# A graph network's near-edge stage: message sums through bf16 parts and turns back, with a deeper software pipeline

## What was changed

- The sums are made the other way round: the messages, split into three bf16 parts (`high`, `mid`, `low`, whose sum stands for the float32 message), are the weights, and the one-hot matrix, now bf16, is the moving operand, 512 columns at a time; two tiles fill the two halves of a bank's partitions. The result is turned: 64 features by 512 nodes.
- ScalarE copies these sums to SBUF (`copy_sums`), TensorE turns them back with eight transposes per group (`flip`, banks 6 and 7), and VectorE adds from there.
- The parts are made by ScalarE (`high`, `mid`) and VectorE (`leave`, `low`).
- The sums use banks 4 and 5 alone, one buffer instead of two.
- The turned ends have four SBUF buffers instead of two.
- Half of the turns of the sources, transposes before, become products with the identity.
- The steps are spread: what a part reads was made by TensorE in the preceding step or earlier; the deepest offset goes from -3 to -12. VectorE's parts are interleaved one by one.

```diff
--- before.py
+++ after.py
@@ -758,15 +758,19 @@
         self.ids = bufs("ids", [P, G], dt=INT32)
         self.source = bufs("source", [P, G, D])
         self.to_edge = bufs("to_edge", [P, WK, G * P], 2)
-        self.to_node = bufs("to_node", [P, G, SPAN], 2)
-        self.endsT, self.hid = bufs("endsT", [P, G * P], 2), bufs("hid", [P, G * P], 2)
-        self.msgs = bufs("msgs", [P, G, D], 2)
+        self.to_node = bufs("to_node", [P, G, SPAN], 2, BF16)
+        self.endsT, self.hid = bufs("endsT", [P, G * P]), bufs("hid", [P, G * P], 2)
+        self.msgs, self.left = bufs("msgs", [P, G, D], 2), bufs("left", [P, G, D], 2)
+        self.parts = bufs("parts", [P, 3, G, D], 2, BF16)
+        self.sumsT = bufs("sumsT", [P, G // 2, SPAN], 2)
         self.rel_in, self.window_in, self.source_in = (
             slots.sems(f"near_{n}", ESLOTS) for n in ("rel_in", "window_in", "source_in"))
         (self.ids_ready, self.to_edge_ready, self.to_node_ready, self.found, self.turned, self.endsT_ready, self.hid_done,
-         self.hid_ready, self.mlp_done, self.msgs_ready, self.summed, self.agg_ready, self.waited) = (
+         self.hid_ready, self.mlp_done, self.msgs_ready, self.summed, self.agg_ready, self.waited, self.high_ready, self.left_ready, self.mid_ready, self.low_ready,
+         self.sumsT_ready, self.flipped) = (
             slots.sem(f"near_{n}") for n in ("ids_ready", "to_edge_ready", "to_node_ready", "found", "turned", "endsT_ready",
-                                             "hid_done", "hid_ready", "mlp_done", "msgs_ready", "summed", "agg_ready", "waited"))
+                                             "hid_done", "hid_ready", "mlp_done", "msgs_ready", "summed", "agg_ready", "waited", "high_ready",
+                                             "left_ready", "mid_ready", "low_ready", "sumsT_ready", "flipped"))
 
 
 def near_sync(nc, sp, c, tabs, t):
@@ -810,43 +814,57 @@
         nc.vector.tensor_copy(t.ids[s][:], c["edge_i"][:, 0, bass.ds(ESLOTS * k + s, 1), :].rearrange("p a j -> p (a j)")
                               ).then_inc(t.ids_ready, 1)
 
-    def to_edge(s, k):
-        dve.wait_ge(t.rel_in[s], 16 * (k + 1))
-        if has(s, k, 2, ESLOTS):
-            dve.wait_ge(t.found, count(s, k, 2, ESLOTS))
-        for w in range(WK):
-            nc.vector.tensor_scalar(t.to_edge[s % 2][:, w, :], t.rel[s][:], c["in_window"][:, w:w + 1], None,
-                                    ALU.is_equal).then_inc(t.to_edge_ready, 1)
-
-    def to_node(s, k):
-        if has(s, k, 2, ESLOTS):
+    def to_edge(s, k, w):
+        if w == 0:
+            dve.wait_ge(t.rel_in[s], 16 * (k + 1))
+            if has(s, k, 2, ESLOTS):
+                dve.wait_ge(t.found, count(s, k, 2, ESLOTS))
+        nc.vector.tensor_scalar(t.to_edge[s % 2][:, w, :], t.rel[s][:], c["in_window"][:, w:w + 1], None,
+                                ALU.is_equal).then_inc(t.to_edge_ready, 1)
+
+    def to_node(s, k, pair):
+        if pair == 0 and has(s, k, 2, ESLOTS):
             dve.wait_ge(t.summed, 2 * count(s, k, 2, ESLOTS))
-        for j in range(G):
+        for j in (pair, pair + 1):
             nc.vector.tensor_scalar(t.to_node[s % 2][:, j, :], c["in_span"][:],
                                     c["rel_col"][:, bass.ds(ESLOTS * k + s, 1), j:j + 1].rearrange("p a j -> p (a j)"), None,
                                     ALU.is_equal).then_inc(t.to_node_ready, 1)
 
     def bias(s, k):
         dve.wait_ge(t.mlp_done, count(s, k, 0, ESLOTS))
-        if has(s, k, 2, ESLOTS):
-            dve.wait_ge(t.summed, 2 * count(s, k, 2, ESLOTS))
         nc.vector.tensor_tensor(t.msgs[s % 2][:], bank[3][:, 0:G * D].rearrange("p (j d) -> p j d", d=D),
                                 c["mb2_row"][:, :].unsqueeze(1).to_broadcast([P, G, D]), ALU.add).then_inc(t.msgs_ready, 1)
 
-    def add(s, k):
-        _, at = nc.values_load_multi_w_load_instructions(
+    def leave(s, k):
+        dve.wait_ge(t.high_ready, count(s, k, 0, ESLOTS))
+        nc.vector.tensor_tensor(t.left[s % 2][:], t.msgs[s % 2][:], t.parts[s % 2][:, 0], ALU.subtract).then_inc(t.left_ready, 1)
+
+    def low(s, k):
+        dve.wait_ge(t.mid_ready, count(s, k, 0, ESLOTS))
+        nc.vector.tensor_tensor(t.parts[s % 2][:, 2], t.left[s % 2][:], t.parts[s % 2][:, 1], ALU.subtract).then_inc(t.low_ready, 1)
+
+    places = {}
+
+    def place(s, k):
+        places[s] = nc.values_load_multi_w_load_instructions(
             c["at_i"][0:1, bass.ds((ESLOTS * k + s) * G, G)], engines=(mybir.EngineType.DVE,), min_val=0,
-            max_val=LAST_AT * D, skip_runtime_bounds_check_because=CLAMPED)
-        for j in range(G):
-            if j % 2 == 0:
-                dve.wait_ge(t.summed, 2 * count(s, k, 1, ESLOTS) + j // 2 + 1)
-            if j > 0 or has(s, k, 1, ESLOTS):
-                dve.wait_ge(t.agg_ready, G * count(s, k, 1, ESLOTS) + j)
-            here = c["agg"][:, bass.ds(at[j], AB * D)]
-            nc.vector.tensor_tensor(here, bank[4 + 2 * (s % 2) + j // 2][:, j % 2 * AB * D:(j % 2 + 1) * AB * D], here,
-                                    ALU.add).then_inc(t.agg_ready, 1)
-
-    rounds_of_blocks(dve, [(0, ids), (0, to_edge), (-3, add), (-2, bias), (-2, to_node)], ESLOTS, GROUPS)
+            max_val=LAST_AT * D, skip_runtime_bounds_check_because=CLAMPED)[1]
+
+    def add(s, k, j):
+        if j % 2 == 0:
+            dve.wait_ge(t.flipped, 2 * count(s, k, 1, ESLOTS) + j // 2 + 1)
+        if j > 0 or has(s, k, 1, ESLOTS):
+            dve.wait_ge(t.agg_ready, G * count(s, k, 1, ESLOTS) + j)
+        here = c["agg"][:, bass.ds(places[s][j], AB * D)].rearrange("p (b d) -> p b d", d=D)
+        sums = bank[6 + j // 2][:].rearrange("p (b h d) -> p b h d", h=2, d=D)[:, :, j % 2, :]
+        nc.vector.tensor_tensor(here, sums, here, ALU.add).then_inc(t.agg_ready, 1)
+
+    def of(part, i):
+        return lambda s, k: part(s, k, i)
+
+    rounds_of_blocks(dve, [(-12, place), (-12, of(add, 0)), (-8, bias), (-12, of(add, 1)), (-8, of(to_node, 0)),
+                           (-12, of(add, 2)), (-8, leave), (-12, of(add, 3)), (-8, of(to_node, 2)), (0, ids), (-8, low),
+                           (-2, of(to_edge, 0)), (-2, of(to_edge, 1)), (-2, of(to_edge, 2))], ESLOTS, GROUPS)
 
 
 def near_scalar(nc, act, c, t):
@@ -855,9 +873,9 @@
     def copy_ends(s, k):
         act.wait_ge(t.turned, count(s, k, 0, ESLOTS))
         act.wait_ge(t.found, count(s, k, 0, ESLOTS))
-        if has(s, k, 2, ESLOTS):
-            act.wait_ge(t.hid_done, count(s, k, 2, ESLOTS))
-        nc.scalar.copy(t.endsT[s % 2][:], bank[s % 2][:]).then_inc(t.endsT_ready, 1)
+        if has(s, k, ESLOTS, ESLOTS):
+            act.wait_ge(t.hid_done, count(s, k, ESLOTS, ESLOTS))
+        nc.scalar.copy(t.endsT[s][:], bank[s % 2][:]).then_inc(t.endsT_ready, 1)
 
     def relu(s, k):
         act.wait_ge(t.hid_done, count(s, k, 0, ESLOTS))
@@ -865,7 +883,24 @@
             act.wait_ge(t.mlp_done, count(s, k, 2, ESLOTS))
         nc.scalar.activation(t.hid[s % 2][:], bank[2][:], ACT.Relu, bias=c["mb1_col"][:, 0:1]).then_inc(t.hid_ready, 1)
 
-    rounds_of_blocks(act, [(-2, relu), (-1, copy_ends)], ESLOTS, GROUPS)
+    def high(s, k):
+        act.wait_ge(t.msgs_ready, count(s, k, 0, ESLOTS))
+        if has(s, k, 2, ESLOTS):
+            act.wait_ge(t.summed, 2 * count(s, k, 2, ESLOTS))
+        nc.scalar.copy(t.parts[s % 2][:, 0], t.msgs[s % 2][:]).then_inc(t.high_ready, 1)
+
+    def mid(s, k):
+        act.wait_ge(t.left_ready, count(s, k, 0, ESLOTS))
+        nc.scalar.copy(t.parts[s % 2][:, 1], t.left[s % 2][:]).then_inc(t.mid_ready, 1)
+
+    def copy_sums(s, k):
+        for pair in range(G // 2):
+            act.wait_ge(t.summed, 2 * count(s, k, 1, ESLOTS) + pair + 1)
+            if has(s, k, 2, ESLOTS):
+                act.wait_ge(t.flipped, 2 * count(s, k, 2, ESLOTS))
+            nc.scalar.copy(t.sumsT[s % 2][:, pair, :], bank[4 + pair][:]).then_inc(t.sumsT_ready, 1)
+
+    rounds_of_blocks(act, [(-6, relu), (-8, high), (-10, copy_sums), (-4, copy_ends), (-8, mid)], ESLOTS, GROUPS)
 
 
 def near_tensor(nc, pe, c, t):
@@ -889,18 +924,16 @@
         if has(s, k, 2, ESLOTS):
             pe.wait_ge(t.endsT_ready, count(s, k, 2, ESLOTS))
         for j in range(G):
-            if j % 2:
-                last = nc.tensor.transpose(bank[s % 2][0:D, j * P:(j + 1) * P], t.source[s][:, j, :], c["ident"][:])
-            else:
-                last = nc.tensor.matmul(bank[s % 2][D:2 * D, j * P:(j + 1) * P], t.source[s][:, j, :], c["ident"][:],
-                                        start=True, stop=True)
+            half = D - j % 2 * D
+            last = nc.tensor.matmul(bank[s % 2][half:half + D, j * P:(j + 1) * P], t.source[s][:, j, :], c["ident"][:],
+                                    start=True, stop=True)
         last.then_inc(t.turned, 1)
 
     def hidden(s, k):
         pe.wait_ge(t.endsT_ready, count(s, k, 0, ESLOTS))
         if has(s, k, 1, ESLOTS):
```

(36 more changed lines are left out.)

## The computation

```python
idx_i = edge_index[1]
idx_j = edge_index[0]
x_i = x[idx_i]                       # the edge's own (target) node, sorted
x_j = x[idx_j]                       # the other end, anywhere
msgs = relu(concatenate([x_i, x_j], axis=-1) @ mW1 + mb1) @ mW2 + mb2   # 128 -> 128 -> 64
agg = jax.ops.segment_sum(msgs, idx_i, num_segments=x.shape[0])
out = relu(concatenate([x, agg], axis=-1) @ uW1 + ub1) @ uW2 + ub2
```

## The kernel as it stood

| | before |
|---|---|
| median of 3 runs | 2766.14 us (2765.93 to 2768.13) |
| profiled execution, its own time | 2766.31 us |
| span of its profile | 2764.2 us |
| mean granted TensorE clock | 0.717 of full speed |
| TensorE busy | 1849.4 us (67%) |
| VectorE busy | 1620.4 us (59%) |
| ScalarE busy | 772.1 us (28%) |
| GpSimd busy | 1735.1 us (63%) |

### Its profile

The page is one execution under the profiler, slowest core; times in us unless marked ns, Lnnn a source line. Parts: engine busy times, 40 slices in busy tenths (PEclk is TensorE's granted clock), DMA queues, the critical chain, the costliest instruction groups (busy, mean ns, idle before and its releaser), DMA issues. The chain is left out here.

```text
span 2764.2 us, 53759 instructions
## 1 busy us (share of the span) xinstructions
PE 1849.4 (67%) x14634; PEld 1632.2 (59%) x14634; DVE 1620.4 (59%) x5295; ACT 772.1 (28%) x2750; POOL 1735.1 (63%) x1398
## 2 busy tenths in 40 slices
PE   5877555555555555555553001999999999997998
PEld 3547455555444445555543000888888888886776
DVE  6967555555555555555555297556565656563554
ACT  3763222222222222222222032111111111111665
POOL 3767888888888888888888644444444444541222
PEclk9995555555555555555555555999999999998999
DMA  3766444444444444444442165333333333322664
GB/s 121 249 223 165 87 86 86 89 91 88 89 86 86 86 85 86 86 87 91 89 86 23 34 200 184 93 81 81 81 80 82 80 82 79 82 70 51 183 182 148
DMA packets 342553, 285.83 MB, mean 103 GB/s; under 512 B 144834, under 2 KB 260970, under 8 KB 342484
## 3 DMA queue, kind: packets, MB, share of 16 engines
q1 hardware_dynamic: 259028, 246.06, 30.3%
q0 software_dynamic: 81536, 38.61, 12.5%
q10 hardware_dynamic: 1920, 0.37, 0.1%
HBM read 219.53 MB, written 65.34 MB: 103 GB/s over the span
## 5 line engine op out<-in xcount | busy, mean ns | idle before, releaser
L1060 POOL DMA_INDIRECT x<-e_sums,e_to x392 | 621.8, 1586 | 126.3 <-issue 118.2
L797 POOL DMA_INDIRECT e_near_source<-h,e_near_ids x392 | 391.6, 999 | 405.3 <-DVE e_near_ids L810 310.6
L1299 PE MATMUL bank<-e_parts,e_same 128*128 128x64 bf16 x2940 | 172.8, 240 | 629.2 <-DVE e_parts L1158 629.2
L1045 POOL DMA_INDIRECT e_ends<-wh,e_ids x392 | 469.4, 1197 | 132.7 <-issue 100.0
L1299 PEld LDWEIGHTS bank<-e_parts,e_same 128*128 128x128 bf16 x2940 | 159.4, 129 | 645.2 <-issue 645.2
L1251 PE MATMUL bank<-e_window,e_onehot 128*128 128x64 f32 x2352 | 525.2, 422 | 16.6 <-DMA e_window<-wh 16.6
L1251 PEld LDWEIGHTS bank<-e_window,e_onehot 128*128 128x128 f32 x2352 | 511.8, 332 | 16.8 <-issue 16.7
L1197 ACT ACTIVATE e_sq<-e_ends 128x64 f32<-128x64 f32 x784 | 188.6, 242 | 725.8 <-DMA e_ends<-wh,e_ids 725.7
L926 PEld LDWEIGHTS bank<-e_near_msgs,e_near_to_node 128*128 128x128 f32 x3136 | 368.5, 193 | 7.3 <-DVE e_near_to_node L825 2.3
L926 PE MATMUL bank<-e_near_msgs,e_near_to_node 128*128 128x64 f32 x3136 | 363.9, 275 | 2.2 <-DVE e_near_to_node L825 2.2
L846 DVE TENSOR_TENSOR agg_sb<-bank,agg_sb 128x256 f32 x392 | 166.3, 424 | 323.5 <-PE bank L926 297.7
(11 more groups left out here) (147 smaller groups left out, 2847.6 us busy)
## 6 DMA issues: line engine op xcount, KB each, us to landing
e_window<-wh SPq DMA_DIRECT2D x392, 96.0 KB
e_near_window<-h SPq DMA_DIRECT2D x392, 96.0 KB
e_owners<-ends SPq DMA_DIRECT2D x98, 256.0 KB, 3.3
e_targets<-ends SPq DMA_DIRECT2D x98, 256.0 KB, 3.7
n_x<-x SPq DMA_DIRECT2D x98, 256.0 KB, 3.1
n_x<-in_x_dram SPq DMA_DIRECT2D x49, 256.0 KB, 2.8
wh<-n_wh SPq DMA_DIRECT2D x49, 256.0 KB, 2.0
x<-n_x SPq DMA_DIRECT2D x49, 256.0 KB, 2.3
```

Source lines behind the costliest of these rows:

```text
L797: pool.indirect_dma_start(out=t.source[s][:, j, :], out_offset=None, in_=tabs["h1"], in_offset=bass.IndirectOffsetOnAxis(ap=t.ids[s][:, j: ...
L1045: pool.indirect_dma_start(out=t.ends[s][:, j, at, :], out_offset=None, in_=gathered_tab, in_offset=bass.IndirectOffsetOnAxis(ap=t.ids[s][: ...
L1060: pool.indirect_dma_start(out=added_tab, out_offset=bass.IndirectOffsetOnAxis(ap=t.to[s][:, j:j + 1], axis=0), in_=t.sums[s][:, j, :], in_ ...
L1299: last = nc.tensor.matmul(bank[6 + s % 2][:, i * D:(i + 1) * D], t.same[s][:, same_block(j, i), :], t.parts[s][:, part, j, :], start=j == ...
```

## Forecast, written ahead of the run

TensorE was taken to bound the edge phase; 6.1 us of work plus a 2.1 to 2.2 us wait made 8.25 us steps, 12 us more, plus 13 us filling: 2791 us, 8 in 10 between 2745 and 2850, slower 0.74.

## Timing with the edit

New time over old: 1.0636, so slower.

The changed kernel takes 2941.04 us (2937.33 to 2944.49, 8 runs) against 2766.03 us for the kernel before in the same series: slower, ratio 1.0636, 95% interval 1.0624 to 1.0647.

A forecast was written before the change was run, and what follows sets the result against it.

The forecast's parts named there:

- TensorE bounds the kernel there, 8.12 us per group: Bulk of the rewritten edge phase: TensorE busy 100 of 100 us at clock 1.00, 8.12 us per group, 98 times.
- The change takes TensorE's own work from 8.12 to 6.1 us: TensorE's stages per group in the edge phase: cheaper sums and source turns, eight turns back added, sum 6.1 us.
- Two column halves of the array work at the same time with 512 bf16 columns, as they do in find: TensorE's new sums: twelve bf16 products of 512 columns alternate array halves like find, estimated at 1.3 us.
- A loop over ScalarE holds TensorE for 2.1 to 2.2 us in each step: Edge phase: sums wait for ScalarE's copies, behind relu and bf16 copy after hidden; TensorE stands 2.1 to 2.2 us.
- So a step takes 8.25 us: Edge-phase step: TensorE's work plus its wait gives 8.25 us against 8.12, about 12 us more over 98 groups.
- Filling the deeper pipeline costs 13 us more: Start of the edge phase: pipeline twelve steps deep instead of three, TensorE short of work while filling, 13 us more.
- Strongest way to the other side: the chain adds only 1.6 us: ScalarE's chain overlaps better, adding only 1.6 us to a step of 7.7 us: about 2740 us; faster given 0.17.

## Looking back

### Why the prediction was wrong in size and right in direction

The main cause of the measured slowdown is that the changed kernel makes TensorE idle for about 2.1 us at the start of nearly each of 98 steps, and that with this idle time its granted clock falls, in most steps, to the lower level, 1.2 GHz, for part of the work behind it. With useless products put into the idle stretch, and nothing else changed, the time went from 2941 to 2807 us, the mean clock of the steady part from 0.85 to 1.00, and the mean step from 9.87 to 8.46 us. That is the clock's price, 134 us by the medians and 126 us by the length of this stage in the two traces (993.5 and 867.2 us). What is left against the kernel before (2762 us in the series of that run) is 45 us. A step at full clock is 8.48 us instead of 8.12, about 35 us in 98 steps, because the change saves 1.77 us of TensorE's work per step and adds a wait of 2.12 us. The rest is a longer filling and emptying of the pipeline. So the direction did not hang on the clock, but three quarters of the size did.

- *TensorE bounds the kernel there, 8.12 us per group.* Right: with the turns of the sources as products alone, the kernel before had steps of 7.37 us, 0.75 less, and took 74 us less, which is 98 times as much.
- *The change takes TensorE's own work from 8.12 to 6.1 us.* Nearly right: at full clock it is 6.35 us. By the starts of the stages of a step at full clock, the sums take 1.42 us (forecast 1.3), the turns back 1.02 (0.9), the find 1.36 (1.5), the turns of the sources 0.53 (0.5), the message layer 0.95 (0.9) and the hidden layer 1.07 with its drain (0.96 without).
- *Two column halves of the array work at the same time with 512 bf16 columns, as they do in find.* Right: the twelve products take 1.42 us, 0.12 us each. In the trace the two of a pair, one for each half, start within 0.004 us of each other, and the next pair 0.21 us later. This agrees with the Trainium skill, "TensorEngine Tiling (Array Packing)", section Key Properties: different tiles of the array can load weights and multiply in parallel.
- *A loop over ScalarE holds TensorE for 2.1 to 2.2 us in each step.* The sums wait for ScalarE's copies of the preceding group's sums, and these stand behind a relu that waits for TensorE's last products of the step before. Right, and shown twice. In the trace of the changed kernel ScalarE's relu starts when the hidden products end, the bf16 copy and both copies of the sums follow, and TensorE stands for 2.05 to 2.12 us, until 0.06 us behind the last copy. With those copies moved ahead of the relu the idle time ahead of the sums was gone and the kernel took 2643.5 us, 297 us less. This also refutes the rival that the turned arrangement is too much work: it is the same work in another order.
- *So a step takes 8.25 us.* This is the step that failed. The sum priced the idle 2.1 us as time only and took every product at the full clock, from rows of a kernel whose TensorE never stood still in this stage. Without a fall of the clock a step is 8.48 us, 0.23 more than forecast (about 23 us in 98 steps). The fall adds 1.39 us to the mean step, 136 us in 98 steps; it is the term that was left out. The prediction did not ask what the idle time would do to the clock, and the range was drawn round the loop's length alone.
- *Filling the deeper pipeline costs 13 us more.* Missed in the changed kernel: 25.9 us of the stage remain beside 98 mean steps, 24.4 in the kernel before. In the first steps TensorE has few stages and does each step in about 5 us, at the pace of the gathered rows; the work that is missing there is made up by shorter steps at the end (6.4 and 6.8 us between the sums at 2674.70, 2681.11 and 2687.95). What remains depends on how long a steady step is, since the short steps are counted against it. Where the clock did not fall in the steady part it was more than before: 38 us with the useless products (867.2 us, steps of 8.46) and 32 us with the copies moved (704.9 us, steps of 6.87).
- *Strongest way to the other side: the chain adds only 1.6 us.* It did not happen: the wait was as long as forecast.

With what was measured the sum is 2791 forecast, + 23 for the longer full-clock step, - 12 for the fill, + 136 for the clock = 2938, against 2941. As the fill is what remained of the stage, this says only that no large term lies outside the stage.

The trace of before held a warning. These are TensorE's busy share and its granted clock, in tenths (9 is 90% or more), in 40 slices of the whole execution:

```profile
PE   5877555555555555555553001999999999997998
PEclk9995555555555555555555555999999999998999
```

In the first layer's edge phase (from the fourth slice on) TensorE is busy at five tenths, and the granted clock is 0.5 in nearly all slices, while the second layer's edge phase, without idle time, has 1.00. The Trainium skill, "TensorE: Matmul & The Clock Gate", section "HAM oscillation — how this bites in real kernels", describes bursts of products of about 2 us between waits of 3 to 5 us, in which the clock falls back, so that each burst starts at the lower clock. The changed kernel's trace agrees that periodic waits let the clock fall again and again (a mean of 0.85). It differs in two things: waits of 2.1 us were enough here, and the slow part was not always the start of the work behind the wait, as one step had its sums in 1.57 us and only then its turns back in 1.97 instead of 1.09.

What stays open: between 1.2 us of idle time (clock 1.00, 2805 us) and 2.1 us (0.85, 2941 us) nothing was tried, and whether the fall hangs on the length of the wait, on TensorE's share of busy time or on the kind of instructions around it was not told apart. The eight transposes per step that turn the sums back do not bring it about by themselves, since the kernel with the copies moved has them too, at a clock of 1.00. That kernel still waits 0.53 us per step for VectorE; taking that away wasn't tried either.

### What to carry to other kernels

When a change gives a saturated TensorE less work but a periodic wait, price the wait twice: as time, and as a risk that the products behind it run at half speed; here the second was about 130 of the 175 us lost. Before spreading stages over steps, go through the order of each engine's list: a part that only needs the work of a step ago must not stand behind one that needs the last work of the step just ended; moving two copies ahead of a relu was worth 297 us of 2941. It took the mean step from 9.87 to 6.87 us, of which 1.4 us is the clock's part and 1.6 us the wait's. Useless products in the idle stretch tell in one run how much of the time the clock costs.

### What the runs showed of the hardware that was not expected

- With an idle stretch of 2.1 us per step the granted clock fell again and again (mean 0.85; 80 of 91 steps took about 10 us and 10 took 8.5); with 1.2 us of it left idle the clock was 1.00 over 200 us. Four useless products per step were worth as much as eight: 2805.0 and 2807.5 us.
- Two transposes and two products of 128 x 64 float32 blocks, alternating, took 1.18 us; four products of the same blocks took 0.49 us, although they are eight instructions instead of six. The cause of the difference was not looked into. The same turn written as a product was 2.4 times as fast next to other products on the other half of the array.
- VectorE's comparison against the same float16 row took 0.34 us with a bf16 result and 0.48 us with a float32 result (means of one, 128 x 512), as these lines of the two kernels, before and after, show:

```profile
L825 DVE TENSOR_SCALAR e_near_to_node<-in_span,rel_col 128x512 f32<-128x512 f16 x50 | 20.9, 479 | 0.0
```

```profile
L829 DVE TENSOR_SCALAR e_near_to_node<-in_span,rel_col 128x512 bf16<-128x512 f16 x40 | 12.1, 344 | 0.0
```
